# Expert rows stored in slot order and gathered by GpSimd during attention: one change to a macaron block on one Trainium2 core

## The chip, the cores and the metric

The kernel runs on one core of one Trainium2 chip. The metric is the device time of one execution in microseconds (us), lower is better. The kernel before was timed in three runs. Single stages are read from one more execution that the hardware profiler recorded.

## The reference

Three sublayers stand in a row over x, 8 batches of 256 tokens of 128 features, 2048 tokens in all:

```
x = x + 0.5 * experts(layernorm(x))
x = x + attention(layernorm(x))
x = x + 0.5 * experts(layernorm(x))          # the same weights again

experts: p = softmax(x @ Wr + br); the top 2 of 8 experts, their weights divided by their sum
         h = layernorm(relu(x @ W1[e] + b1[e])) * g1[e] + be1[e]      # 512 features
         y = layernorm(relu(h @ W2[e] + b2[e])) * g2[e] + be2[e]      # 128 features
         out[token] = sum over its 2 experts of weight * y
attention: differential and causal, 2 x 8 heads of 8 features; o is scaled by rsqrt(mean(o*o) + eps) per head
```

All of it is in float32 in the reference.

## The kernel before

Stages are named f1 (experts), at (attention) and f2 (experts). Each engine has its own program, and semaphores join them; nothing but the order in which the code is written sets the order on an engine. `SLOT_TILES` is 39 and `PAIRS` is 20.

**Routing.** In an expert stage every token is chosen by two experts. VectorE works out for every (token, choice) its slot in an order sorted by expert (`posf`, and as an integer `posi`, a column for each choice k and token tile t at `k * TT + t`), and for every slot of the 39 tiles of 128 slots the token whose row belongs there (`slot_u`) and the row of the scratch `y_scratch` to which the result goes (`dest_u`). `dest_u` is the token's own place, so that the two results of a token stand at fixed rows behind `YBASE`; slots without a token go to spare rows behind them.

**The expert loop.** Tiles go in pairs. For each pair GpSimd gathers two tiles of normed rows with an indirect DMA each (`gather`, line 308), TensorE turns them (`turn_x`, line 578) and multiplies (`hidden`, line 586), ScalarE applies ReLU (`wide`, line 429), TensorE turns the result (line 595), ScalarE copies it (line 451), TensorE multiplies again (`second`, line 604), VectorE scales and normalises (lines 807 to 833) and ScalarE writes the finished tile to `yo` (`finish`, line 444), of which there are two halves, used in turn. GpSimd scatters each tile of `yo` to `y_scratch` (`store`, line 315). PE, ACT and DVE run pairs 2 to 15 of the 20 in a hardware loop of two pairs; GpSimd's part is written out: the gathers of pair p + 4, then the stores of pair p - 1.

**The seam.** In `moe_sync` SyncE waits for all stores of the stage and then loads the two rows of every token with plain DMAs, 256 KB for a batch, into `yk` (line 296), all eight batches, each token's rows at `yk[:, t, k]`. TensorE meanwhile runs matmuls without use, `keep_warm(47)` at the head of `att_tensor` and `keep_warm(18)` in turn 0.

**Attention.** `turn(t)` on each engine holds four stages of four batches: A, normalisation, projection and splitting of batch t; B, row maxima of batch t - 1; C, exponentials and values of batch t - 2; D, output of batch t - 3. In stage A VectorE takes statistics (line 1268), GpSimd raises the variance to the power -1/2 (`ars`, line 953, the short power), VectorE normalises (line 1281), and after projection splits q and k into three bf16 parts (from line 1291). In stage D GpSimd raises the mean squares to -1/2 (`orr`, line 959, the long power). x must hold the expert result before its statistics are taken: batches 0 and 1 are combined by VectorE in `early_combine` (line 1259), batch 0 ahead of turn 0 and batch 1 inside turn 0, between the normalisation and the splitting of batch 0; batches 2 to 7 are combined by GpSimd (`combine`, lines 935 to 946), batch t + 1 in turn t, behind the short power. A semaphore counts each load. In f2 the loads and the combination come behind the loop in the same way, then the output leaves.

## Time and profile before

| | us |
|---|---|
| median of 3 runs | 513.09 |
| lowest and highest of them | 510.8 and 514.0 |
| the profiled execution | 512.43 |
| its span in the trace | 510.7 |
| first expert loop with its first and last pairs, in the trace | about 51 to 164 |
| attention | about 170 to 345 |
| second expert loop | about 381 to 494 |

The span runs from the first to the last recorded instruction. PE is TensorE, PEld its weight loads, DVE VectorE, ACT ScalarE, POOL GpSimd and SP SyncE; SPq is SyncE's own queue of DMA issues. A row of the timeline gives start, duration, engine, line, operation, what it writes and reads, and in brackets how long the engine had been idle before it and what it waited for. "issue" means that the profile shows nothing it waited for. A transfer's time to landing counts from the start of its issue.

### The profile page before, as it was taken

How to read it: one execution, taken by the hardware profiler on the slowest of the kernel's cores; microseconds unless marked ns; L12 is line 12 of the kernel's file. 1: busy time of each engine (PE TensorE's matmuls, PEld its weight loads, DVE VectorE, ACT ScalarE, POOL GpSimd, SP SyncE). 2: the span in 40 equal slices, each digit the busy share in tenths (PEclk: the TensorE clock that was granted, in tenths of full speed). 3: DMA queues.
4: the chain of work that ended last, by engine and by line, in shares of the span. 5: the costliest groups of instructions: out<-in, count | busy, mean ns of one | idle time of the engine just before them, and what ended most of it. 6: DMA issues, size and time to landing. Idle time of an engine off the chain costs nothing.

```text
span 510.7 us, 11938 instructions
## 1 busy us (share of the span) xinstructions
PE 442.4 (87%) x3771; PEld 294.3 (58%) x3781; DVE 355.9 (70%) x1243; ACT 292.3 (57%) x587; POOL 228.5 (45%) x282
## 2 busy tenths in 40 slices
PE   8998888899998967888988997776998889998896
PEld 7653665666664435555655555445546566666654
DVE  5785476777777376887887885656835677777764
ACT  1493876566564256778778786463006656656540
POOL 8674467767734022045045022040053776776430
PEclk9988999999999997999999998896979999999999
DMA  8901111111210500000000000001011111112017
GB/s 248 308 13 31 31 40 49 46 47 46 51 27 32 162 10 1 3 2 3 3 0 0 0 3 1 1 2 82 1 34 29 48 46 48 46 51 45 27 37 242
DMA packets 13734, 24.19 MB, mean 47 GB/s; under 512 B 3466, under 2 KB 6210, under 8 KB 13443
## 3 DMA queue, kind: packets, MB, share of 16 engines
q1 hardware_dynamic: 8306, 12.93, 8.1%
q0 software_dynamic: 5392, 10.80, 7.5%
q8 instruction: 21, 0.34, 0.3%
q14 instruction: 15, 0.11, 0.1%
HBM read 15.43 MB, written 8.26 MB: 46 GB/s over the span
## 4 chain that ended last, share of the span: by engine, by line
DVE 33%; PE 29%; ACT 16%; issue 11%; DVEq 4%; DMA 3%; POOL 2%; SPq 0%; ACTq 0%; POOLq 0%
DVE st L795 9%; ACT wide L429 8%; DVE mx L1317 4%; DVE yy L810 3%; DVE st L816 3%; DVE yy L814 2%; ACT early L986 2%; DMA yk<-y_scratch 2%; PE bank L554 2%; PE bank L1101 2%; ACT wide L978 2%; PE bank L1162 2%; PE bank L1586 2%; PE bank L1123 2%; DVEq L810 2%
## 5 line engine op out<-in xcount | busy, mean ns | idle before, releaser
L308 POOL DMA_INDIRECT xg<-xn_scratch,slot_u x78 | 76.5, 981 | 73.7 <-DVE slot_u L759 36.9
L315 POOL DMA_INDIRECT y_scratch<-yo,dest_u x78 | 77.3, 990 | 58.0 <-ACT yo L444 42.1
L604 PEld LDWEIGHTS bank<-w2c,hT 128*128 128x128 f32 x624 | 73.4, 191 | 43.3 <-issue 43.3
L604 PE MATMUL bank<-w2c,hT 128*128 x624 | 78.1, 278 | 17.5 <-DVE yy L810 16.0
L586 PE MATMUL bank<-w1s,xT 128*128 x156 | 73.7, 593 | 0.6 <-ACT xT L422 0.6
L1317 DVE TENSOR_REDUCE mx<-bank 128x4 f32<-128x1024 f32 (+1 forms) x48 | 58.5, 1221 | 19.4 <-PE bank L1132 19.4
L986 ACT ACTIVATE early<-bank 128x768 f32<-128x768 f32 x64 | 51.8, 813 | 24.4 <-PE bank L1152 23.9
L795 DVE BATCH_NORM_STATS2 st<-wide 128x6 f32<-128x512 f32 x78 | 50.2, 685 | 22.2 <-ACT wide L429 20.8
L451 ACT COPY hT<-bank 128x1024 f32<-128x1024 f32 (+1 forms) x40 | 39.6, 990 | 22.0 <-PE bank L595 22.0
L595 PE MATMUL bank<-ident,wide 128*128 128x128 f32 x312 | 42.3, 278 | 6.8 <-ACT wide L429 5.9
L437 ACT ACTIVATE sd<-mv,eps_c 128x2 f32<-128x2 f32 (+1 forms) x40 | 11.8, 296 | 57.8 <-DVE mv L821 57.8
L595 PEld LDWEIGHTS bank<-ident,wide 128*128 128x128 f32 x312 | 33.6, 141 | 15.3 <-ACT wide L429 10.4
L429 ACT ACTIVATE wide<-bank 128x1024 f32<-128x1024 f32 (+1 forms) x40 | 39.4, 984 | 3.3 <-PE bank L586 3.3
L953 POOL TENSOR_TENSOR ars<-ave,neg_half 128x2 f32<-128x2 f32 x8 | 5.6, 704 | 77.5 <-DVE ave L1276 77.5
L959 POOL TENSOR_TENSOR orr<-oms,neg_half 128x16 f32<-128x16 f32 x7 | 20.4, 2909 | 39.7 <-DVE oms L1352 39.7
L586 PEld LDWEIGHTS bank<-w1s,xT 128*128 128x128 f32 x156 | 26.6, 190 | 19.4 <-issue 19.4
L978 ACT COPY wide<-bank 128x1024 bf16<-128x1024 bf16 x32 | 32.2, 1012 | 6.0 <-PE bank L1101 5.8
L810 DVE SCALAR_TENSOR_TENSOR yy<-bank,r,b2p 128x128 f32<-128x128 f32 x78 | 25.2, 351 | 12.3 <-DVE r L807 11.5
L1144 PE MATMUL bank<-mxT,sel 64*128 64x384 bf16 x128 | 22.0, 340 | 9.8 <-ACT early L986 8.1
L511 PE MATMUL bank<-iota_rep,ones 128*128 128x512 bf16 x109 | 29.3, 423 | 0.7 <-issue 0.6
L444 ACT ACTIVATE yo<-yz,r 128x128 f32<-128x128 f32 x78 | 27.1, 394 | 3.9 <-DVE yz L833 3.2
L833 DVE SCALAR_TENSOR_TENSOR yz<-yy,mv,g2b 128x128 f32<-128x128 f32 x78 | 24.0, 348 | 0.0
(288 smaller groups left out, 856.7 us busy)
## 6 DMA issues: line engine op xcount, KB each, us to landing
yk<-y_scratch SPq DMA_DIRECT2D x16, 256.0 KB, 3.2
w1s<-in_L_ffn_W_dram SPq DMA_DIRECT2D x1, 2048.0 KB, 9.8
xn_scratch<-xn SPq DMA_DIRECT2D x2, 1024.0 KB, 4.4
xg<-xn_scratch,slot_u POOLq DMA_INDIRECT x78, 2.6
y_scratch<-yo,dest_u POOLq DMA_INDIRECT x78, 2.3
out_dram<-xs SPq DMA_DIRECT2D x8, 128.0 KB, 2.3
g2b<-in_L_ffn_g_dram POOLq DMA_DIRECT2D x1, 512.0 KB, 5.6
early<-in_L_attn_Wq_dram SPq DMA_DIRECT2D x1, 64.0 KB, 15.6
```

The lines of the kernel that those rows point to most:

```text
L308: pool.indirect_dma_start(out=xg[:, u, :], out_offset=None, in_=xn_dram, in_offset=bass.IndirectOffsetOnAxis(ap=slot_u[:, n:n + 1], axis=0 ...
L315: pool.indirect_dma_start(out=y_dram, out_offset=bass.IndirectOffsetOnAxis(ap=dest_u[:, 2 * p + j:2 * p + j + 1], axis=0), in_=yo[:, p % 2 ...
L429: act.activation(hh[:, u, 0:k, :], banks[:, 1 + 2 * u:1 + 2 * u + k, :], ACT.Relu).then_inc(S["relu"], 1)
L451: act.copy(hT[:, u, 0:k, :], banks[:, 5:5 + k, :]).then_inc(S["hTc"], 1)
L586: last = pe.matmul(bank[1 + 2 * u + j][:], xT[:, u, j, :], w1s[:, bass.ds(e * FF, FF)], start=True, stop=True)
L595: last = pe.transpose(bank[5 + j][:, c * P:c * P + P], hh[:, u, j, c * P:(c + 1) * P], ident[:])
L604: last = pe.matmul(bank[7][:, j * DIM:(j + 1) * DIM], hT[:, u, j, c * P:(c + 1) * P], w2c[:, bass.ds(e * (FC * DIM) + c * DIM, DIM)], star ...
L795: last = dve.bn_stats(st1[:, u, j, :], hh[:, u, j, :])
L810: last = dve.scalar_tensor_tensor(yy[:, u, j, :], bank[7][:, j * DIM:(j + 1) * DIM], r1[:, u, j:j + 1], b2p[:, bass.ds(e * DIM, DIM)], ALU ...
L978: act.copy(dst[:, slot, :, u * P:u * P + P], src.bitcast(BF16).rearrange("p (a e) -> p a e", e=P)).then_inc(A[name + "Tc"], 1)
L986: act.activation(prob[:, g], quad[:, low:low + 2, 0:3 * P], ACT.Exp).then_inc(A["prob"], 1)
L1317: dve.tensor_reduce(mx[:, c:c + 2 * per].rearrange("p (a q) -> p q a", q=2), quad[:, low:low + 2, :].rearrange("p q (a e) -> p q a e", a=p ...
```

## The change

In the first expert stage `yo` is no longer scattered to the tokens' places. SyncE stores each pair of tiles with one plain DMA at its slots, 128 KB, and 64 KB for the last single tile. The plain loads of `yk` go. GpSimd gathers instead: `rows(b)` issues four indirect DMAs for batch b, one for each of 2 token tiles and 2 choices, with the slot numbers `posi` as the index. `rows(0)` stands behind a wait for all stores, ahead of turn 0; in turn 0 come the first short power, `rows(1)` and `rows(2)`; in turn t the four of batch t + 2, behind the powers and the combine. VectorE's `early_combine` waits for four gathers in place of one load. GpSimd's turns are written out and no loop any more. `posi` becomes unsigned, `dest_f` and `dest_u` are worked out in f2 alone, and the first warming block has 59 matmuls in place of 47. The second expert stage moves its data as before, with the semaphores of its loads renamed.

GpSimd from the last gather of the first expert loop into turn 1 of attention, before (brackets name the semaphore waited for: `f1_yf` finished tiles, `at_var` the variance of a batch, `f1_yld0` rows of an even batch, `at_xn` its normalisation):

```order
L308 DMA xg<-xn_scratch,slot_u 128x128 [waits f1_xTp]
L315 DMA y_scratch<-yo,dest_u 9248x128 [waits f1_yf] x11
L953 TENSOR_TENSOR ars<-ave,neg_half 128x2 [waits at_var] x2
L946 TENSOR_TENSOR gpad<-eps_c 1x1 [waits f1_yld0,at_xn]
L935 TENSOR_TENSOR yk<-yk,gate 128x512
```

and in the changed kernel:

```order
L314 DMA xg<-xn_scratch,slot_u 128x128 [waits f1_xTp]
L950 DMA yk<-y_scratch,posi 128x128 [waits f1_yst1,f1_yst0]
L950 DMA yk<-y_scratch,posi 128x128 x3
L979 TENSOR_TENSOR ars<-ave,neg_half 128x2 [waits at_var]
L950 DMA yk<-y_scratch,posi 128x128 x4
L950 DMA yk<-y_scratch,posi 128x128 [waits f1_yld0]
L950 DMA yk<-y_scratch,posi 128x128 x3
L979 TENSOR_TENSOR ars<-ave,neg_half 128x2 [waits at_var]
L969 TENSOR_TENSOR gpad<-eps_c 1x1 [waits f1_yld0,at_xn]
L958 TENSOR_TENSOR yk<-yk,gate 128x512
```

The stores have left GpSimd. Four gathers stand ahead of the first short power, and eight between the first and the second.

VectorE in turn 0 of attention in the changed kernel, from batch 0's variance on (`at_rs` is the short power, `f1_yld1` the rows of an odd batch, `at_qkv` ScalarE's copies of q and k); apart from line numbers and the name of what the combines wait for, before has the same rows:

```order
L1305 TENSOR_SCALAR ave<-amv 128x2 [waits at_astep]
L1310 TENSOR_SCALAR axn<-xs,amv,ars 128x128 [waits at_rs]
L1310 TENSOR_SCALAR axn<-xs,amv,ars 128x128
L1288 SCALAR_TENSOR_TENSOR xs<-yk,gate,xs 128x128 [waits f1_yld1]
L1288 SCALAR_TENSOR_TENSOR xs<-yk,gate,xs 128x128
L1288 SCALAR_TENSOR_TENSOR xs<-yk,gate,xs 128x128 [waits f1_pcomb] x2
L1320 TENSOR_SCALAR hT<-hT 128x512 [waits at_qkv]
```

Nothing moved here: the second combine still stands ahead of the first splitting operation.

The diff, cut to its core:

```diff
@@ -274,30 +274,36 @@
         NMASK = 18
-        LOADED = [(0, 0), (4 * 16, 4 * 16, 0, 0)]
-
-        def loads(b, last):
-
-            ring = [sems[k][n] for k in (("f1", "f2") if last else ("f1",)) for n in ("yld0", "yld1")]
-            return ring[b % len(ring)], LOADED[last][b % len(ring)] + 16 * (b // len(ring) + 1)
-
-        def moe_sync(sp, S, first, last):
+        ROWS = 16 * 2 * TOPK
+
+        def loads(b):
+
+            ring = (sems["f2"]["yld0"], sems["f2"]["yld1"], sems["f1"]["dest"], s_ld_w2)
+            return ring[b % 4], 16 * (b // 4 + 1) + (16 if b % 4 == 3 else 0)
+
+        def moe_sync(sp, S, first):
             sp.wait_ge(S["xn"], TT)
             sp.dma_start(xn_dram.rearrange("(p t) d -> p t d", p=P), xn[:]).then_inc(S["xnst"], 16)
+            if first:
+                for p in range(PAIRS):
+                    k = min(2, SLOT_TILES - 2 * p)
+                    sp.wait_ge(S["yf"], p + 1)
+                    sp.dma_start(y_dram[2 * p * P:(2 * p + k) * P, :].rearrange("(j p) d -> p j d", p=P), yo[:, p % 2, 0:k, :]
+                                 ).then_inc(S[f"yst{p % 2}"], 16)
+                return
             sp.wait_ge(S["yst0"], 16 * PAIRS)
             sp.wait_ge(S["yst1"], 16 * (SLOT_TILES - PAIRS))
             rows_y = y_dram[YBASE:YBASE + TOPK * TOK, :].rearrange("(p a) d -> p a d", p=P)
             for b in range(BATCH):
-                loaded, full = loads(b, last)
-                if full > LOADED[last][b % len(LOADED[last])] + 16:
+                loaded, full = loads(b)
+                if b >= 4:
                     sp.wait_ge(loaded, full - 16)
                 sp.dma_start(yk[:, 2 * b:2 * b + 2].rearrange("p t k d -> p (t k) d"), rows_y[:, 4 * b:4 * b + 4, :]).then_inc(loaded, 16)
-            if last:
-                for b in range(BATCH):
-                    sp.wait_ge(S["comb"], COMBINED[b])
-                    sp.dma_start(out[b].rearrange("(u p) d -> p u d", p=P), xs[:, 2 * b:2 * b + 2, :]).then_inc(s_out, 16)
+            for b in range(BATCH):
+                sp.wait_ge(S["comb"], COMBINED[b])
+                sp.dma_start(out[b].rearrange("(u p) d -> p u d", p=P), xs[:, 2 * b:2 * b + 2, :]).then_inc(s_out, 16)
         def moe_gpsimd(pool, S, first):
             pool.wait_ge(S["xnst"], 16)
...
@@ -322,6 +328,12 @@
                 pool.wait_ge(S["xTp"], p - 1)
                 for j in tiles[p]:
                     gather(2 * p + j, 2 * (p % 2) + j)
+            if first:
+                for p in range(PAIRS - 4):
+                    pool.wait_ge(S["xTp"], p + 3)
+                    for j in tiles[p + 4]:
+                        gather(2 * p + 8 + j, 2 * (p % 2) + j)
+                return
             pool.wait_ge(S["dest"], 1)
             for p in range(PAIRS):
                 if p + 4 < PAIRS:
...
@@ -439,7 +451,7 @@
             def finish(m, u, k=2):
                 act.wait_ge(S["yz"], m + 1)
                 if not (isinstance(m, int) and m < 2):
-                    act.wait_ge(S[f"yst{u}"], (m - u) * 16)
+                    act.wait_ge(S[f"yst{u}"], (m - u) * (8 if first else 16))
                 for j in range(k):
                     last = act.activation(yo[:, u, j, :], yz[:, u, j, :], ACT.Copy, scale=r2[:, u, j:j + 1])
                 last.then_inc(S["yf"], 1)
...
@@ -767,8 +779,9 @@
                     step(ins)
                 src = dst
             ins.then_inc(S["eid"], 1)
-            step(dve.scalar_tensor_tensor(dest_f[:], slot_f[:], 0.0, spare[:], ALU.is_equal, ALU.mult))
-            dve.tensor_tensor(dest_u[:], dest_f[:], slot_f[:], ALU.add).then_inc(S["dest"], 1)
+            if not first:
+                step(dve.scalar_tensor_tensor(dest_f[:], slot_f[:], 0.0, spare[:], ALU.is_equal, ALU.mult))
+                dve.tensor_tensor(dest_u[:], dest_f[:], slot_f[:], ALU.add).then_inc(S["dest"], 1)
             dve.wait_ge(S["gexp"], 1)
             step(dve.tensor_scalar(m12[:, 0, :], gden[:], 2.0, 2.0, ALU.mult, ALU.add))
...
@@ -927,17 +940,27 @@
             return [not isinstance(t, int) or 0 <= t - k < BATCH for k in range(4)]
         def att_gpsimd(pool, S):
-            def combine(b, par):
-
-
-                hold_pool(S[f"yld{par}"], (b - par) * 8 + 16)
-                y = yk[:, bass.ds(b * 2, 2), :, :]
-                pool.tensor_tensor(y, y, gate[:, :, bass.ds(b * 2, 2)].rearrange("p k t -> p t k")[:, :, :, None].to_broadcast([P, 2, TOPK, DIM]),
+            def rows(b):
+
+                if b >= 2:
+                    pool.wait_ge(S[f"yld{b % 2}"], b // 2 * ROWS)
+                for t in (2 * b, 2 * b + 1):
+                    for k in range(TOPK):
+                        c = k * TT + t
+                        pool.indirect_dma_start(out=yk[:, t, k, :], out_offset=None, in_=y_dram[0:SLOT_TILES * P, :],
+                                                in_offset=bass.IndirectOffsetOnAxis(ap=posi[:, c:c + 1], axis=0)
+                                                ).then_inc(S[f"yld{b % 2}"], 16)
+
+            def combine(b):
+
+                hold_pool(S[f"yld{b % 2}"], b // 2 * ROWS + ROWS)
+                y = yk[:, 2 * b:2 * b + 2, :, :]
+                pool.tensor_tensor(y, y, gate[:, :, 2 * b:2 * b + 2].rearrange("p k t -> p t k")[:, :, :, None].to_broadcast([P, 2, TOPK, DIM]),
                                    ALU.mult).then_inc(S["pcomb"], 1)
                 hold_pool(S["pcomb"], b * 2 + 1)
                 pool.tensor_tensor(ysum[:], y[:, :, 0], y[:, :, 1], ALU.add).then_inc(S["pcomb"], 1)
                 hold_pool(S["pcomb"], b * 2 + 2)
-                x2 = xs[:, bass.ds(b * 2, 2), :]
+                x2 = xs[:, 2 * b:2 * b + 2, :]
                 pool.tensor_tensor(x2, x2, ysum[:], ALU.add).then_inc(S["comb"], 1)
             def hold_pool(semaphore, n):
...
@@ -945,25 +968,31 @@
                 pool.wait_ge(semaphore, n)
                 pool.tensor_tensor(gpad[:, 1:2], eps_c[0:1, :], eps_c[0:1, :], ALU.add)
-            def turn(t, par):
+            pool.wait_ge(S["yst0"], 8 * PAIRS)
+            pool.wait_ge(S["yst1"], 8 * PAIRS)
+            rows(0)
+            for t in range(BATCH + 3):
                 A_, B_, C_, D_ = stages_of(t)
                 if A_:
                     pool.wait_ge(A["var"], t + 1)
                     pool.tensor_tensor(ars[:], ave[:], neg_half[:, 0:2], ALU.pow).then_inc(A["rs"], 1)
-                if A_ and not (isinstance(t, int) and t in (0, BATCH - 1)):
+                if t == 0:
+                    rows(1)
+                if A_ and t not in (0, BATCH - 1):
                     pool.wait_ge(A["xn"], t + 1)
-                    combine(t + 1, 1 - par)
-                if D_ and not (isinstance(t, int) and t == BATCH + 2):
+                    combine(t + 1)
+                if D_ and t != BATCH + 2:
                     pool.wait_ge(A["msq"], t - 2)
                     pool.tensor_tensor(orr[:], oms[:], neg_half[:, 0:2 * HEADS], ALU.pow).then_inc(A["rms"], 1)
-                if isinstance(t, int) and t == BATCH + 1:
+                if t + 2 < BATCH:
+                    rows(t + 2)
+                if t == BATCH + 1:
                     F = sems["f2"]
                     pool.wait_ge(F["mv"], TT - 4)
                     pool.tensor_scalar(sdev[:, 0:TT - 4], mv[:, 0:TT - 4, 1], EPS, None, ALU.add).then_inc(F["sd"], 1)
                     pool.wait_ge(F["sd"], 1)
                     pool.tensor_tensor(rstd[:, 0:TT - 4], sdev[:, 0:TT - 4], neg_half[:, 0:TT - 4], ALU.pow).then_inc(F["sd"], 1)
-            turns(pool, turn)
         def att_scalar(act):
             act.activation(spad[:], eps_c[:], ACT.Exp)
...
@@ -1093,7 +1122,7 @@
             pe.wait_ge(sems["f1"]["ya"], PAIRS)
             pe.wait_ge(s_mask, NMASK)
-            keep_warm(47)
+            keep_warm(59)
             def turn8(src, u, dst):
...
@@ -1251,7 +1280,7 @@
             def early_combine(b):
                 S = sems["f1"]
-                dve.wait_ge(*loads(b, False))
+                dve.wait_ge(sems["f1"][f"yld{b}"], ROWS)
                 for k in range(TOPK):
                     for t in range(2 * b, 2 * b + 2):
                         if k:
```

## Rows read from the trace of the kernel before

**Rows 1.** The page, costliest groups: GpSimd's indirect stores.

```profile
L315 POOL DMA_INDIRECT y_scratch<-yo,dest_u x78 | 77.3, 990 | 58.0 <-ACT yo L444 42.1
```

**Rows 2.** The chain of waits, inside the first expert loop: start us, us.

```profile
129.10 1.01 ACT wide L429
...
135.18 1.01 ACT wide L429
...
140.13 1.01 ACT wide L429
```

**Rows 3.** The waits, 75 to 140 us: total us, times, longest us.

```profile
POOL y_scratch L315 <- ACT yo L444: 5.9, 6, 1.1
DVE r L807 <- issue: 5.9, 6, 1.0
...
PE bank L604 <- DVE yy L810: 5.6, 6, 1.0
```

**Rows 4.** The timeline, all engines, over the seam.

```profile
162.71 10.09 PE L1092 MATMUL bank<-iota_rep,ones 128*128 128x512 bf16 x46
...
163.42 0.40 ACT L444 ACTIVATE yo<-yz,r 128x128 f32<-128x128 f32 x1 [0.52 <-DVE yz L833]
...
164.53 0.97 POOL L315 DMA_INDIRECT y_scratch<-yo,dest_u  x1 [0.30 <-issue]
...
166.84 10.29 SPq L296 DMA_DIRECT2D yk<-y_scratch  x8
169.83 1.14 DVE L1259 SCALAR_TENSOR_TENSOR xs<-yk,gate,xs 128x128 f32<-128x128 f32 x4 [4.06 <-DMA yk<-y_scratch]
...
172.06 0.74 POOL L953 TENSOR_TENSOR ars<-ave,neg_half 128x2 f32<-128x2 f32 x1 [6.56 <-DVE ave L1276]
...
173.35 1.14 DVE L1259 SCALAR_TENSOR_TENSOR xs<-yk,gate,xs 128x128 f32<-128x128 f32 x4
...
173.50 0.44 PE L1220 MATMUL bank<-ident,axn 128*128 128x128 f32 x2 [0.69 <-DVE axn L1281]
...
176.01 3.83 PE L1092 MATMUL bank<-iota_rep,ones 128*128 128x512 bf16 x17
...
176.40 0.43 DVE L1291 TENSOR_SCALAR hT<-hT 128x512 f32<-128x512 f32 x1 [1.91 <-ACT hT L1040]
...
180.71 0.62 PE L1101 MATMUL bank<-ident,k 128*128 128x128 bf16 x8 [0.87 <-DVE q L1309]
...
181.62 0.70 POOL L953 TENSOR_TENSOR ars<-ave,neg_half 128x2 f32<-128x2 f32 x1 [8.82 <-DVE ave L1276]
```

**Rows 5.** The chain of waits over the seam, the last store.

```profile
164.53 2.23 DMA y_scratch<-yo,dest_u
```

**Rows 6.** The timeline of GpSimd in a steady turn of attention.

```profile
220.88 2.92 POOL L959 TENSOR_TENSOR orr<-oms,neg_half 128x16 f32<-128x16 f32 x1 [0.47 <-DVE oms L1352]
233.15 0.70 POOL L953 TENSOR_TENSOR ars<-ave,neg_half 128x2 f32<-128x2 f32 x1 [9.34 <-DVE ave L1276]
```

**Rows 7.** Stretches of 2 us: engines' busy time, then granted clock, DMA share, GB/s.

```profile
190.00:192.00 2.00, 0.51 (x12) 0.34 (x12) 2.00 (x4) 0.62 (x1) 0.00 (x0) 1.00 0.03 8
192.00:194.00 2.00, 0.55 (x6) 0.55 (x7) 2.00 (x8) 0.00 (x0) 0.00 (x0) 0.52 0.01 4
194.00:196.00 2.00, 1.90 (x19) 1.64 (x18) 1.82 (x10) 1.36 (x2) 0.00 (x0) 0.50 0.00 0
```

**Rows 8.** SyncE's eight stores of the output, 128 KB each (line 300).

```profile
DMA to landing us min/median/max: 1.8/2.3/3.3
```

**Rows 9.** The gathers of `xg`: the line (duration ns), two starts from the timeline.

```profile
L308 POOL DMA_INDIRECT xg<-xn_scratch,slot_u x78: 941/965/1132, 38.8 to 470.0; - x78
...
DMA to landing us min/median/max: 2.5/2.6/4.4
...
38.79 1.13 POOL L308 DMA_INDIRECT xg<-xn_scratch,slot_u  x1 [2.71 <-DVE slot_u L759]
...
42.74 0.95 POOL L308 DMA_INDIRECT xg<-xn_scratch,slot_u  x1 [0.31 <-issue]
```

More of the change, by code:

```diff
@@ L159, in build @@
         posf = sb("posf", [P, TOPK * TT])
-        posi = sb("posi", [P, TOPK * TT], I32)
-        hi_i = sb("hi_i", [P, TOPK * TT], I32)
+        posi = sb("posi", [P, TOPK * TT], U32)
+        hi_i = sb("hi_i", [P, TOPK * TT], U32)
         hi_f = sb("hi_f", [P, TOPK * TT], BF16)
@@ L731, in moe_vector @@
             step(dve.tensor_copy(posi[:], posf[:]))
-            step(dve.tensor_scalar(hi_i[:], posi[:], 7, None, ALU.arith_shift_right))
+            step(dve.tensor_scalar(hi_i[:], posi[:], 7, None, ALU.logical_shift_right))
             step(dve.tensor_copy(hi_f[:], hi_i[:]))
@@ L884, in combine_tensor @@
             for b in PE_BATCHES:
-                pe.wait_ge(*loads(b, True))
+                pe.wait_ge(*loads(b))
                 for t in (2 * b, 2 * b + 1):
@@ L894, in weigh_rows @@
             def weigh_rows(b, done):
-                dve.wait_ge(*loads(b, True))
+                dve.wait_ge(*loads(b))
                 for k in range(TOPK):
@@ L1505, in _ @@
             for k in sems:
-                moe_sync(sp, sems[k], k == list(sems)[0], k == list(sems)[-1])
+                moe_sync(sp, sems[k], k == list(sems)[0])
             sp.wait_ge(s_out, 16 * BATCH)
```

## The prediction

> **What bounds the kernel now.** I read the profile in four steps. First the costliest groups, for what the change takes from GpSimd: 78 indirect stores cost it 77.3 us over both expert loops, and 42.1 us of the time ahead of them is waiting for ScalarE's `yo` [rows 1]. Half belong to the first loop.
>
> Second the chain of waits inside the first loop, to see what paces it. Two pairs take 11.0 us: the ReLU of ScalarE (`wide`) starts at 129.10, 135.18 and 140.13, so bodies of 6.08 and 4.95 us alternate [rows 2]. GpSimd issues eight indirect transfers in those 11.0 us, at 1.29 us each (0.99 busy [rows 1] and 0.30 between two) 10.3 us, so it is nearly full; yet once in two pairs it waits about 1 us for `yo`, 5.9 us in six times [rows 3]. The waits between 75 and 140 us show no engine waiting for `xg` or for a store; those that differ from body to body are VectorE's reciprocal waiting for nothing the profile shows (the loop's head and its register loads, 5.9 us, 6 times) and TensorE behind it (5.6 us, 6 times) [rows 3]. So the loop is paced by the round through TensorE, ScalarE and VectorE, and GpSimd runs beside it.
>
> Third the timeline over the seam between loop and attention, where I expect the change to be decided. The last `yo` ends at 163.42 + 0.40 = 163.82, GpSimd stores it at 164.53, the load of `yk` starts at 166.84, and VectorE's first combine starts at 169.83; then come the first power at 172.06, the second combine at 173.35, and the splitting of q and k at 176.40 [rows 4]. The chain of waits goes by way of the last store, 2.23 us [rows 5], and the load. Nothing else can run in attention until batch 0 is combined. TensorE only runs its warming matmuls [rows 4].
>
> Fourth GpSimd's timeline in a steady turn of attention and the granted clock by stretches, for what GpSimd has free and what a longer wait does to TensorE [rows 6, 7].
>
> **The first loop: 0.** Removed from GpSimd are 39 stores. By the waits above no engine waits for them [rows 3], so the 50 us (39 x 1.29) that GpSimd gains come off nothing. SyncE, idle there, gets 20 direct stores, and ScalarE's wait before it reuses a half of `yo` looks back two pairs, 11 us, against a store of about 2.2 us. Two VectorE operations on `dest` go (0.4 us), ahead of a point where VectorE waits anyway for TensorE's sums. I cost the loop at 0; the bounds are 0 and -9 us, the latter being a rival below.
>
> **The first batch: +3.2 us.** The last pair's store now leaves SyncE directly behind `yo`, at about 163.95 instead of 164.53. The trace has no direct store of this size into the scratch; the nearest are the 128 KB stores of the output, 1.8 to 3.3 us, median 2.3, and the indirect store of the same tile, 2.23 us [rows 5, 8]. I take 2.2: landed at 166.15 (bounds 165.8 to 167.2). Before, one load of 256 KB followed at once. Now GpSimd issues four gathers of 64 KB. The nearest rows are the gathers of `xg`, of the same size and form: starts at 38.79 and, as the fourth, 42.74, so 3.95 us from the first to the fourth, and 2.5 to 4.4 us, median 2.6, from the start of one to its landing [rows 9]. With 0.25 us for the wake-up the first starts at 166.4, the fourth at 170.35, and all have landed at 172.95. The combine starts at 173.05, against 169.83: +3.2 us. Store and gather cost 9.1 us between the last `yo` and the combine, where 6.0 stood.
>
> **The second batch: +4.3 us more.** VectorE's order is unchanged: combine 0, statistics, norm, combine 1, and only then the split of q and k. Combine 1 had its data long before, since SyncE loaded all eight batches in a row. Now GpSimd does the first power before it issues batch 1. The power moves from 172.06 to 175.3 and ends at 176.0; the four gathers start at 176.1 and end their issue by 181.3; the fourth starts at 180.05 and lands at 182.65. Combine 1 (1.14 us [rows 4]) then runs from 182.75 to 183.9, and the split starts at 183.95. Before it started at 176.40, when ScalarE's copies were there; with the first delay alone that would be 179.6. So the wait costs 4.35 us more, and the seam as a whole +7.5 us. Behind the waiting combine stand the split, the pieces, the statistics of batch 1 and so the second power; behind those, TensorE's transposes of k and q, which started at 180.71 [rows 4] and now start at about 188.2. Everything in the first turns hangs on this one chain, so I see no slack that gives any of it back.
>
> **The later batches: 0.** The third batch follows the second without a wait: 181.4 to 186.5 on GpSimd. The second power, at 181.62 before [rows 4], is due at 189.1, so it is free by 2.6 us. In a steady turn GpSimd is idle from the end of the long power, 220.88 + 2.92 = 223.80, to 233.15, 9.35 us [rows 6]; four gathers at 1.27 take 5.1 of it, 4.2 are left. Each batch is asked for two turns ahead (one for batch 2), some 18 us, against 2.6 for landing. Without that cover a gather would delay the short power, and the norm behind it, by the excess.
>
> **TensorE's clock: +1.2 us.** The 12 extra warming matmuls take 12 x 0.22 (10.09 / 46 [rows 4]) = 2.6 us and end at about 175.4, before the transposes of the normed rows, due at 173.5 + 3.2 = 176.7: they cost nothing and leave a gap of 1.3 us. But the second warming block ends at 179.84 + 3.2 = 183.0, and the transposes of k start at 188.2: TensorE stands still for 5.1 us. In this trace it was busy 0.51 of 2 us in 190 to 192, and ran at 0.52 and then 0.50 of full speed (1.2 GHz) from 192 until past 196 [rows 7]. So I expect a low stretch from about 188 too. Its bounds: nothing, if it merges with the later one, or even a gain of 1.5 us should the later one vanish, and +3 us, if another 6 us run at half speed and half of them are lost. The beginning is ScalarE's copies and VectorE's maxima, which half speed hardly delays; I take 1.2. The Trainium skill says in "TensorE: Matmul & The Clock Gate" (Why this matters for your kernels) that idle gaps of TensorE between bursts send it back to half rate; by that rule the low stretch is certain and the sum stays, without it the sum would be 1.2 us lower.
>
> **Sum.** 0 + 3.2 + 4.3 + 0 + 1.2 = +8.7 us. The profiled execution took 512.43 us (span 510.7), which gives 521.1; from the median of 513.09 it is 521.8. I say 521.4. A measurement of this kernel tells about 1% from no change, 5.1 us.
>
> **Rivals.**
> 1. GpSimd was the pacemaker of the loop (not slower than before). For it: the engine is 93% taken there. Against it: no wait for its transfers, and its own wait for `yo` [rows 3]. Were it so, the eight long bodies would fall to the short one's time: 8 x (6.08 - 4.95) = 9.0 us, and 521.4 - 9.0 = 512.4 us. It decides from 3.6 us on, 0.45 per long body, when the result comes within 1%.
> 2. The second batch costs little, because gathers of `y_scratch` issue or land faster than those of `xg`, and the clock holds: 512.4 + 3.2 + 1.5 = 517.1. Against it: 78 gathers, none landed in less than 2.5 us [rows 9].
> 3. The gathers make GpSimd late for its powers. For it: they now run beside VectorE's copies and splits, which had GpSimd idle. Against it: in the loop they ran beside VectorE at 0.94 to 1.13 us [rows 9]. Were they twice as long, four would take 10.2 us, 0.85 more than is free, five turns 4.2 us: 525.6. The Trainium skill has this mechanism in "SBUF — State Buffer" (SBUF: two separate sides): GpSimd can't write descriptors while VectorE holds the port they share. By the rule each batch would be late by a VectorE operation or two; by the rows by nothing.
> 4. The clock falls and stays low through the first two turns: twice the low stretch, about 3 us more, 524.4.
>
> **Chances.** The forecast 0.68 (its own range 518.5 to 524); rival 1 0.07; rival 2 0.08; rivals 3 and 4 together 0.14; something else 0.03. The low end of the unknown costs is a store at 1.8 (-0.4), gathers at 2.5 (-0.2) and a clock that gives 1.5 back (-2.7): 518.1; the high end is gathers that land at 4.4 twice (+3.6) and 3 us of clock (+1.8): 526.8. Below 518.2 lie 0.03 of the forecast, rival 2 and most of rival 1. That makes slower 0.81, same 0.16, faster 0.03; the range of 516 to 526 takes in rivals 2 to 4 and leaves out rival 1 and the ends.
>
> **What would show it.** In the changed profile: bodies of 6.08 and 4.95 us still alternate; the first combine starts 9.1 us after the last `yo` ends; between norm and split VectorE waits some 6 us for a gather; GpSimd is idle before each short power; the clock is 0.50 somewhere in 187 to 195. The forecast is wrong if the loop gets shorter than 11.0 us for two pairs, if the second wait is missing, or if a power starts later behind its releaser than before.

## The result, and the profile after

The changed kernel takes 519.14 us (median of 10 runs, 516.36 to 520.3) against 511.15 us for the kernel before in the same comparison (10 runs, 509.39 to 514.0): a ratio of 1.0140, 95% interval 1.0112 to 1.0168, slower by 8.0 us. 521.4 had been forecast, +8.7. The profiled execution of the changed kernel took 516.71 us (span 514.9), near the lowest of its runs.

**The loop.** The page's costliest groups show GpSimd's 39 stores of the second loop that remain, and the 32 gathers that are new, where [rows 1] had 78 stores.

```profile
L321 POOL DMA_INDIRECT y_scratch<-yo,dest_u x39 | 38.5, 988 | 28.1 <-ACT yo L456 20.2
L950 POOL DMA_INDIRECT yk<-y_scratch,posi x32 | 32.8, 1024 | 36.2 <-DMA y_scratch<-yo 27.5
```

The chain of waits in the same stretch as [rows 2]: start us, us.

```profile
128.81 1.01 ACT wide L441
...
134.90 1.01 ACT wide L441
...
139.85 1.01 ACT wide L441
```

The waits, 75 to 140 us, beside [rows 3]: total us, times, longest us.

```profile
POOL xg L314 <- PE bank L590: 40.0, 12, 3.9
...
DVE r L820 <- issue: 5.9, 6, 1.0
...
PE bank L616 <- DVE yy L823: 5.7, 6, 1.0
```

The bodies are 6.09 and 4.95 us as before, and the two waits that make the long one long are unchanged. GpSimd's freed time stands in the first row: 40.0 us in 12 waits for TensorE, where it waited 5.9 us for `yo`. The loop took nothing from it. From the first `wide` to the end of the last `yo` it takes 111.12 us before and 111.33 after.

**The seam.** The timeline from the last `yo` to the transposes of k, the places of [rows 4]: start us, us, engine, line, operation, tiles, count, in brackets the idle time before and what ended it.

```profile
163.29 0.40 ACT L456 ACTIVATE yo<-yz,r 128x128 f32<-128x128 f32 x1 [0.52 <-DVE yz L846]
...
165.99 0.94 POOL L950 DMA_INDIRECT yk<-y_scratch,posi  x1 [27.51 <-DMA y_scratch<-yo]
...
172.34 1.14 DVE L1288 SCALAR_TENSOR_TENSOR xs<-yk,gate,xs 128x128 f32<-128x128 f32 x4 [6.69 <-DMA yk<-y_scratch,posi]
...
174.57 0.74 POOL L979 TENSOR_TENSOR ars<-ave,neg_half 128x2 f32<-128x2 f32 x1 [3.90 <-DVE ave L1305]
...
175.50 1.01 POOL L950 DMA_INDIRECT yk<-y_scratch,posi  x1 [0.18 <-issue]
...
181.88 1.14 DVE L1288 SCALAR_TENSOR_TENSOR xs<-yk,gate,xs 128x128 f32<-128x128 f32 x4 [5.87 <-DMA yk<-y_scratch,posi]
182.94 0.42 DVE L1320 TENSOR_SCALAR hT<-hT 128x512 f32<-128x512 f32 x1
...
187.24 1.03 PE L1130 MATMUL bank<-ident,k 128*128 128x128 bf16 x8 [4.84 <-DVE q L1338]
...
188.16 0.72 POOL L979 TENSOR_TENSOR ars<-ave,neg_half 128x2 f32<-128x2 f32 x1 [2.60 <-DVE ave L1305]
```

VectorE waits twice for a gather, 6.69 us for batch 0 and 5.87 us for batch 1, and the split of q and k stands right behind the second wait. Each ends a burst of four gathers; the bursts start at 165.99 and 175.50. The chain of waits shows the pieces of the first one, where [rows 5] had a store of 2.23 us.

```profile
163.72 1.53 DMA y_scratch<-yo
165.29 0.70 issue
...
169.73 2.52 DMA yk<-y_scratch,posi
```

SyncE's 20 direct stores land faster than its output stores of [rows 8]:

```profile
DMA to landing us min/median/max: 1.5/1.8/1.8
```

**Steady turns and clock.** GpSimd in a steady turn, as [rows 6], and below it the stretches of 2 us that answer to [rows 7]: busy time of TensorE's matmuls, its weight loads, VectorE, ScalarE and GpSimd, then the granted clock, DMA share and GB/s.

```profile
228.73 2.92 POOL L987 TENSOR_TENSOR orr<-oms,neg_half 128x16 f32<-128x16 f32 x1 [0.47 <-DVE oms L1381]
231.83 1.19 POOL L950 DMA_INDIRECT yk<-y_scratch,posi  x1 [0.18 <-issue]
...
241.11 0.72 POOL L979 TENSOR_TENSOR ars<-ave,neg_half 128x2 f32<-128x2 f32 x1 [4.17 <-DVE ave L1305]
```

```profile
186.00:188.00 2.00, 0.76 (x8) 0.76 (x9) 1.92 (x12) 0.00 (x0) 0.00 (x0) 0.74 0.14 33
188.00:190.00 2.00, 2.00 (x22) 2.00 (x21) 0.68 (x3) 1.69 (x2) 1.12 (x3) 0.50 0.00 0
```

Of GpSimd's 9.34 us [rows 6] the four gathers leave 4.17, and the long power still follows its releaser by 0.47 us. TensorE stood still for 4.84 us and fell to 0.50 of full speed (1.2 GHz) as the transposes of k began.

**Landmarks.** The first loop ended at 163.82 us before and at 163.69 after. Executions start it at different times (last section), so the kernels are compared from the end of the last `yo`. Each number is a start in the timeline less that end, from one profiled execution; "long" is the first power with 16 columns, in turn 1. The last columns hold the ratio to the kernel before with its interval, and the stretches between 180 and 330 us at half clock, read in steps of 1 us; every step below full clock counts, also one that is only partly slow.

| kernel | combine 0 | power 1 | combine 1 | split | power 2 | long | ratio [95%] | half clock, us |
|---|---|---|---|---|---|---|---|---|
| before | 6.01 | 8.24 | 9.53 | 12.58 | 17.80 | 57.06 | 1 | 192-199, 314-322 |
| after | 8.65 | 10.88 | 18.19 | 19.25 | 24.47 | 65.04 | 1.0140 [1.0112, 1.0168] | 186-191, 200-204, 217-222 |
| rows1_before_power | 8.65 | 11.99 | 13.66 | 17.76 | 23.00 | 61.60 | 1.0061 [1.0027, 1.0094] | 179-184, 200-204, 323-327 |
| combine1_behind_pieces | 8.72 | 10.95 | 19.71 | 15.35 | 22.01 | 59.90 | 1.0042 [1.0019, 1.0066] | 195-203 |
| warm_38 | 8.62 | 10.86 | 18.15 | 19.21 | 24.43 | 63.31 | 1.0101 [1.0058, 1.0143] | 196-204 |
| gathers_doubled | 8.55 | 10.79 | 18.20 | 19.26 | 24.48 | 65.24 | 1.0110 [1.0067, 1.0153] | 186-190, 200-204, 217-221 |
| before_pool_loaded | 6.79 | 9.03 | 10.30 | 13.34 | 18.57 | 57.84 | 1.0145 [1.0066, 1.0223] | 200-207 |
| slot_rows_plain_loads | 4.65 | 6.98 | 8.28 | 11.64 | 16.87 | 55.33 | 0.9967 [0.9945, 0.9990] | 192-196, 315-319 |
| combine1_late_warm_turn1 | 8.62 | 10.86 | 19.62 | 15.25 | 21.91 | 58.84 | 1.0023 [0.9995, 1.0050] | 315-327 |
| before_warm_turn1 | 5.98 | 8.21 | 9.50 | 12.54 | 17.77 | 55.84 | 0.9984 [0.9956, 1.0013] | none |
| late_warm_split_wait | 4.86 | 9.99 | 18.76 | 14.39 | 21.04 | 57.91 | 1.0013 [0.9989, 1.0037] | none |

Of the 8.0 us, combine 0 shows 2.64 (8.65 - 6.01). The split is 6.67 late (19.25 - 12.58), so the second wait adds 4.03. From split to power 2 nothing comes or goes (5.22 us in both). At the first long power the delay is 7.98; 1.3 came between, where the clock fell. From there the steady turns add nothing: at the sixth long power the delay is 7.89 (157.67 - 149.78).

The profiled pair differs by 4.3 us (516.71 - 512.43) and not by 8.0. On the traces' own time the sixth long power stands at 313.60 before and 321.36 after, 7.76 us. By the next (333.75 and 339.03) it is 5.28. Here is the clock between them, before:

```profile
316.00:318.00 2.00, 1.57 (x26) 0.98 (x26) 1.41 (x3) 0.81 (x1) 0.50 (x1) 0.50 0.03 8
```

and the same stretch after:

```profile
316.00:318.00 2.00, 1.58 (x26) 1.10 (x26) 1.28 (x3) 1.52 (x4) 0.00 (x0) 1.00 0.00 0
```

The profiled execution of before had a low stretch there and the one of after had none. Kernels without the gathers and with them had one there or a little later (315-319, 315-327, 323-327), so this pair doesn't show that the change decides it.

The rest is in the second expert loop, which the change was to leave alone. These are two starts of `wide` before:

```profile
426.20 1.00 ACT L429 ACTIVATE wide<-bank 128x1024 f32<-128x1024 f32 x1
432.28 1.01 ACT L429 ACTIVATE wide<-bank 128x1024 f32<-128x1024 f32 x1
```

and two after:

```profile
430.54 1.00 ACT L441 ACTIVATE wide<-bank 128x1024 f32<-128x1024 f32 x1
436.52 1.00 ACT L441 ACTIVATE wide<-bank 128x1024 f32<-128x1024 f32 x1
```

The long body is 6.08 us before and 5.98 after, and the second loop takes 110.59 and 109.54 us, 1.05 less. The other kernels built on the one before take 110.6; those built on the changed one take 109.5 to 109.7, except late_warm_split_wait with 110.6. Why is not known. At the end of the second loop the pair is 4.05 us apart, counted from the last `yo` of the first.

The medians measure the whole change, and the pair shows where part of the time is.

### The profile page after: what moved, and what is told of

It reads as the page before. It is cut to its first block, busy times and chain, and to the rows that moved or that the text cites. A ratio compares the mean times of both kernels' runs of the same rounds, so it can differ in the third digit from the quotient of the medians.

```text
span 514.9 us, 11931 instructions
## 1 busy us (share of the span) xinstructions
PE 443.7 (86%) x3783; PEld 295.2 (57%) x3793; DVE 355.2 (69%) x1241; ACT 292.0 (57%) x587; POOL 221.4 (43%) x275
## 4 chain that ended last, share of the span: by engine, by line
DVE 32%; PE 26%; ACT 16%; issue 11%; POOL 5%; DMA 5%; DVEq 4%; SPq 0%; ACTq 0%; POOLq 0%
DVE st L808 9%; ACT wide L441 7%; DVE mx L1346 4%; DVE yy L823 3%; DVE st L829 3%; ACT early L1015 2%; DVE yy L827 2%; ACT wide L1007 2%; PE bank L566 2%; PE bank L1130 2%; PE bank L1481 2%; DVEq L48 2%; PE bank L1191 2%; DVEq L823 2%; PE bank L1173 2%
## 5 line engine op out<-in xcount | busy, mean ns | idle before, releaser
L314 POOL DMA_INDIRECT xg<-xn_scratch,slot_u x78 | 74.9, 960 | 115.4 <-PE bank L590 60.4
L321 POOL DMA_INDIRECT y_scratch<-yo,dest_u x39 | 38.5, 988 | 28.1 <-ACT yo L456 20.2
L950 POOL DMA_INDIRECT yk<-y_scratch,posi x32 | 32.8, 1024 | 36.2 <-DMA y_scratch<-yo 27.5
```

The source lines that it names most:

```text
L314: pool.indirect_dma_start(out=xg[:, u, :], out_offset=None, in_=xn_dram, in_offset=bass.IndirectOffsetOnAxis(ap=slot_u[:, n:n + 1], axis=0 ...
L321: pool.indirect_dma_start(out=y_dram, out_offset=bass.IndirectOffsetOnAxis(ap=dest_u[:, 2 * p + j:2 * p + j + 1], axis=0), in_=yo[:, p % 2 ...
```

## The experiments

Edits are to the changed kernel unless a heading says otherwise.

**1. rows1_before_power.** GpSimd issues batch 1 directly behind batch 0, ahead of the first power.

```diff
             rows(0)
+            rows(1)
             for t in range(BATCH + 3):
...
-                if t == 0:
-                    rows(1)
```

> The changed kernel with the gathers of batch 1 issued ahead of the first short power. My theory (the second wait of VectorE costs what the gathers of batch 1 are issued late, since split stands behind it): eight gathers are issued in a row from 2.3 us behind the last yo, the first power starts 1 to 1.5 us later than in the changed kernel (about 12.3 us behind the last yo), the split starts about 4.2 us earlier (some 15 us behind the last yo in place of 19.25), and the time falls by 4 to 5 us: ratio to the kernel before 1.005 (1.002 to 1.008). Rival (the first batch's store and gather is the whole loss, the second wait is covered elsewhere): the later power adds 1.3 us, ratio 1.016 to 1.018.

The timeline of the experiment:

```profile
179.33 1.18 DVE L1287 SCALAR_TENSOR_TENSOR xs<-yk,gate,xs 128x128 f32<-128x128 f32 x4 [0.21 <-DMA yk<-y_scratch,posi]
...
180.07 2.93 PE L1254 MATMUL bank<-wqkvo,axT 128*128 128x384 f32 x4 [0.46 <-ACT axT L1050]
...
183.43 0.43 DVE L1319 TENSOR_SCALAR hT<-hT 128x512 f32<-128x512 f32 x1 [2.93 <-ACT hT L1068]
```

The same execution in stretches of 2 us, clock in the third column from the end:

```profile
180.00:182.00 2.00, 1.93 (x3) 1.17 (x4) 0.50 (x2) 0.26 (x2) 1.70 (x2) 0.50 0.24 66
```

The wait for batch 1 falls from 5.87 to 0.21 us and the power is 1.11 us later (11.99 against 10.88), as the theory wants. But the split comes at 17.76 and not near 15. It now waits for ScalarE's copies of the projection, whose matmuls took 2.93 us; the same four took 1.56 in the changed kernel. TensorE had fallen to half clock just as they came. That is a cost outside the sum, 1.4 us. The other 1.3 us were an error of the expectation: the split stands 4.3 us behind the power in the kernel before and 4.4 in experiment 2, so a power at 12.0 puts it near 16.3 and not 15. The whole gains 4.0 us in the ratio (1.0140 to 1.0061 of 511); the second wait is a real term.

**2. combine1_behind_pieces.** VectorE does combine 1 behind the split and pieces of batch 0.

```diff
-                if isinstance(t, int) and t == 0:
-                    early_combine(1)
...
                 if A_:
                     pieces(t)
+                if isinstance(t, int) and t == 0:
+                    early_combine(1)
```

> The changed kernel with VectorE's combine of batch 1 moved behind the pieces of batch 0 (ahead of batch 1's statistics), GpSimd's order unchanged. My theory: the split no longer waits for the gathers of batch 1 and starts 4.0 us earlier relative to the last yo (15.2 in place of 19.25 us), the transposes of k as much; the combine then runs without a wait, the second power starts 2.8 us earlier; ratio 1.006 (1.002 to 1.009). Rival (batch 1's own chain, gathers to second power, sets the turn): the second power and with it the rest gain only the 1 us between landing and use, ratio 1.012 to 1.014.

The timeline of the experiment:

```profile
180.67 0.43 DVE L1320 TENSOR_SCALAR hT<-hT 128x512 f32<-128x512 f32 x1 [2.95 <-ACT hT L1069]
...
185.03 1.12 DVE L1288 SCALAR_TENSOR_TENSOR xs<-yk,gate,xs 128x128 f32<-128x128 f32 x4
...
185.17 0.62 PE L1130 MATMUL bank<-ident,k 128*128 128x128 bf16 x8 [1.06 <-DVE q L1338]
```

The split moves from 19.25 to 15.35, 3.90 us earlier, and combine 1 has no wait left. The transposes of k start 1.06 us behind TensorE's warming block and take 0.62 us, not 1.03. Power 2 gains 2.46 us of the 3.90, since combine 1 and the statistics now stand behind the pieces; the long power gains 5.14 us, more than the split, as the low stretch at 187 us is gone too. The rival, that batch 1's own chain sets the turn, would have shown 1 us at the second power and behind it, and a ratio of 1.012 or more. It falls. The split was what the first turns hung on.

**3. warm_38.** The second warming block is longer and covers TensorE's gap.

```diff
-keep_warm(18)
+keep_warm(38)
```

> The changed kernel with 38 in place of 18 warming matmuls in turn 0, so that TensorE is busy through VectorE's second wait. Theory (the idle gap of 4.8 us drops the clock): granted clock 1.00 from 175 to 192 us, the first transposes of k take 0.62 in place of 1.03 us, and the first turns gain 0.4 to 1.3 us; ratio 1.012 (1.009 to 1.015), hardly to be told from 1.014 by the time alone. Rival (the clock falls for another reason): low stretch at 187 us stays, ratio 1.014.

The clock of the experiment around the transposes of k:

```profile
186.00:188.00 2.00, 1.57 (x25) 1.40 (x26) 1.08 (x8) 1.12 (x2) 0.72 (x1) 1.00 0.00 0
```

The low stretch at 187 us is gone, the split stays (19.21), and the long power comes 1.73 us earlier, more than the 0.4 to 1.3 expected. That is what this stretch cost. In the ratio it is 2.0 us (1.0101 against 1.0140), but the intervals overlap, so the whole time alone doesn't show it.

**4. gathers_doubled.** From batch 3 on each gather is issued a second time, into `xg`, which is free by then.

```diff
+                        if b >= 3:
+                            pool.indirect_dma_start(out=xg[:, 2 * (t % 2) + k, :], ...
+                                                    ).then_inc(S[f"yld{b % 2}"], 16)
```

> The changed kernel with every gather of batches 3 to 7 issued twice (the second time into a buffer that is free in attention, counted by the same wait), so GpSimd issues 10.3 us of gathers in a turn in place of 5.1. Theory (9.35 us are free between long and short power, and the norm starts about 1.3 us behind the end of the short power for other reasons): short powers of turns 4 and 5 start about 1 us late, the norms 0 to 0.5 us, whole cost 0 to 2 us, ratio 1.014 to 1.018. Rival (gathers in attention already cost time by running beside VectorE): cost grows with them, 4 us or more, ratio above 1.021.

GpSimd's timeline in the steady turn:

```profile
241.60 0.74 POOL L987 TENSOR_TENSOR ars<-ave,neg_half 128x2 f32<-128x2 f32 x1
243.46 0.18 POOL L977 TENSOR_TENSOR gpad<-eps_c 1x1 f32<-1x1 f32 x1 [1.12 <-DVE axn L1318]
```

Eight gathers fill the 9.3 us. This short power is 78.48 us behind the last `yo`, 1.06 later than in the changed kernel (77.42), but the long powers are only 0.1 to 0.2 later: GpSimd waits 1.12 us for the normed rows where it waited 1.99 in the changed kernel, and that takes up most of the excess. The ratio is not above that of the changed kernel (1.0110 against 1.0140), and the rival wanted more than 1.021. Four gathers a turn cost nothing that these runs can tell.

**5. before_pool_loaded.** An edit of the kernel before: two more short powers per pair on GpSimd in the first loop.

```diff
+                if first:
+                    for c in (4 * p, 4 * p + 2):
+                        pool.tensor_tensor(idle_c[:, c:c + 2], ones[:, 0:2], neg_half[:, 0:2], ALU.pow)
```

> The kernel before with two more short powers (0.7 us each, on columns nobody reads) on GpSimd per pair of the first expert loop, to measure how far GpSimd is from pacing it. Two pairs then cost GpSimd 10.3 + 3.0 = 13.3 us against the loop's 11.03. Theory (GpSimd runs beside the loop; gathers are issued some 4 us before they are needed): the loop keeps its pace until that reserve is used up, then takes GpSimd's, cost 8 x 2.3 - 4.4 = 14 us (10 to 17), ratio 1.020 to 1.033. Rival 1 of the prediction (GpSimd is already the pacemaker): 8 x 3.0 = 24 us, ratio 1.047.

The waits of the experiment, 75 to 140 us:

```profile
PE bank L582 <- DMA xg<-xn_scratch,slot_u: 4.8, 5, 1.6
...
POOL y_scratch L316 <- ACT yo L448: 0.2, 1, 0.2
```

and its chain of waits:

```profile
83.84 1.01 ACT wide L433
...
89.94 1.01 ACT wide L433
...
94.89 1.01 ACT wide L433
```

With the powers GpSimd needs 12.98 us for two pairs, and its wait for `yo` is gone (0.2 us in place of 5.9). Yet the bodies at 94.89 us are still 6.10 and 4.95 us, and they keep to 6.07 and 4.96 until 111.99. The first turning matmul that waits for `xg`:

```profile
109.33 0.33 PE L582 MATMUL bank<-ident,xg 128*128 128x128 f32 x1 [0.81 <-DMA xg<-xn_scratch,slot_u]
```

It comes 58 us behind the first `wide` (51.61). From the first `wide` to the last `yo` the loop took 118.9 us, 7.8 more than the 111.1 of before; the ratio of 1.0145 [1.0066, 1.0223] says 7.4. TensorE also ran at half clock from 118 to 122 us, and what that adds was not measured. A pacemaker would have cost the 24 us of its expectation, from the first body on. My own 10 to 17 us missed as well: GpSimd runs further ahead of TensorE than I had counted, and lives on that lead for almost 60 us.

**6. slot_rows_plain_loads.** SyncE loads the rows of `y_scratch` in slot order by plain transfers, with 47 warming matmuls as before; GpSimd gathers nothing, so tokens get rows of other tokens.

```diff
+                rows_y = y_dram[0:TOPK * TOK, :].rearrange("(p a) d -> p a d", p=P)
+                for b in range(BATCH):
...
+                    sp.dma_start(yk[:, 2 * b:2 * b + 2].rearrange("p t k d -> p (t k) d"), rows_y[:, 4 * b:4 * b + 4, :])
...
             def rows(b):
-...
+                return
```

> The changed kernel without its gathers: SyncE stores in slot order as in the changed kernel and then loads yk by plain DMAs of 256 KB, as the kernel before does, so tokens get rows of other tokens in the first expert stage; 47 warming matmuls as before. It leaves out the gather by token. Theory (the gathers and where they stand are the whole loss; the direct stores by SyncE gain a little): the first combine starts some 5.1 us behind the last yo (6.0 before, 8.65 in the changed kernel), the split some 11.7 us, nothing else moves; ratio 0.998 (0.995 to 1.001). Rival (the direct stores or the written-out GpSimd turns cost something themselves): ratio 1.003 or more.

The timeline of the experiment:

```profile
163.93 0.33 SPq L293 DMA_DIRECT2D y_scratch<-yo  x1
...
165.54 6.55 SPq L301 DMA_DIRECT2D yk<-y_scratch  x5
168.55 1.14 DVE L1288 SCALAR_TENSOR_TENSOR xs<-yk,gate,xs 128x128 f32<-128x128 f32 x4 [2.70 <-DMA yk<-y_scratch]
```

Combine 0 comes 4.65 us behind `yo`: direct stores alone gain 1.36 us on the kernel before, of which 0.94 are left at the split (12.58 - 11.64). The ratio is 0.9967 [0.9945, 0.9990], 1.7 us. It holds the shorter second loop as well (109.57 us against 110.59), so not all of it is the stores'. They are a small gain, and the gathers lose 4.0 us at combine 0 (8.65 - 4.65), of which 2.64 remain against the kernel before.

**7 and 8. combine1_late_warm_turn1, before_warm_turn1.** The first is experiment 2 with 17 warming matmuls in turn 1, the second the kernel before with them. They separate order from clock.

```diff
                         scores(g - 1)
+                        if isinstance(t, int) and t == 1 and g in (5, 6):
+                            warm_free((5, 12)[g - 5])
```

> As combine1_behind_pieces, with 5 and 12 warming matmuls into a free bank behind the fourth and fifth scores of turn 1, where TensorE stands idle for VectorE. Theory (turn 1's idle gaps drop the clock, then the transposes of k and q and the next scores run at half speed): granted clock 1.00 from 175 to 220 us, first long power about 1 to 1.8 us earlier relative to the last yo than the 59.9 us of combine1_behind_pieces, ratio 1.0015 (0.998 to 1.004). Rival (the low stretch costs nothing, since VectorE and ScalarE set the pace there): 59.9 us again and ratio 1.004, or more if the added matmuls are in the way.

> The kernel before with the same 5 and 12 warming matmuls in turn 1. Theory: the low stretch at 192 to 199 us goes, the first long power comes 1 to 1.8 us earlier (57.06 us behind the last yo before), ratio 0.997 (0.994 to 1.000). Rival (no cost of the low stretch): 1.000.

Both run turns 0 to 2 at full clock, so the difference between them has no clock in it: the long power stands at 58.84 against 55.84, 3.0 us, of which 2.6 are there at combine 0 already. By the medians it is 3.6 us (514.45 and 510.87), with the second loop of 7 shorter by 1.0. The warming took 1.2 us off the kernel before at the long power (57.06 to 55.84) and 1.1 off experiment 2 (59.90 to 58.84), but the whole time of the kernel before with it is not told from no change (0.9984 [0.9956, 1.0013]), nor is 514.45 from the 514.63 of experiment 2.

**9. late_warm_split_wait.** As 7, and batch 0's four gathers each have a semaphore of their own, so that VectorE adds each 64 KB as it lands. The four of a batch are issued choice by choice here.

```diff
+                for k in range(TOPK):
+                    for t in (2 * b, 2 * b + 1):
+                        landed = s_g[2 * k + t][0] if b == 0 else S[f"yld{b % 2}"]
...
+                        if b == 0:
+                            dve.wait_ge(*s_g[2 * k + t])
```

> As combine1_late_warm_turn1, and VectorE's combine of batch 0 waits for each of its four gathers by itself (semaphores of the first loop's gathers, whose last counts are known), so three of its four operations run while the later gathers are still under way. Theory (the first combine is 1.14 us long, all of it behind the last landing): the first short power comes 0.8 us earlier relative to the last yo (10.1 in place of 10.9 us), ratio 0.0015 lower than combine1_late_warm_turn1, about 1.000 (0.997 to 1.003). Rival: landings come together at the end, so nothing is gained.

VectorE's combine in the experiment's timeline:

```profile
169.00 0.35 DVE L1299 SCALAR_TENSOR_TENSOR xs<-yk,gate,xs 128x128 f32<-128x128 f32 x1 [2.91 <-DMA yk<-y_scratch,posi]
...
171.49 0.61 DVE L1299 SCALAR_TENSOR_TENSOR xs<-yk,gate,xs 128x128 f32<-128x128 f32 x2 [2.14 <-DMA yk<-y_scratch,posi]
172.69 0.35 DVE L1299 SCALAR_TENSOR_TENSOR xs<-yk,gate,xs 128x128 f32<-128x128 f32 x1 [0.58 <-DMA yk<-y_scratch,posi]
```

Only the last 0.35 us stand behind the last gather, and power 1 comes 0.87 us earlier than in 7 (9.99 against 10.86). The kernel takes 512.84 us, ratio 1.0013 [0.9989, 1.0037], the best that keeps the gathers and no measurable difference from the kernel before. Its second loop was the long one of 110.6 us. No version that computes the whole reference was measurably faster than the kernel before.

## Why the prediction was right, and where it was off

**The first loop, 0: measured +0.2.** From the first `wide` to the end of the last `yo` the loop takes 111.1 us in both executions of the kernel before with the loop untouched and 111.3 in all eight with the changed stores. So the loop gained nothing and lost 0.2 us. Experiment 5 shows why nothing was to be had: with GpSimd fuller than full, the loop kept its pace for almost 60 us. Rival 1, the pacemaker, is refuted.

**The first batch, +3.2: measured +2.64.** The mechanism was right. Three of the four pieces were sized a little high: the store lands in 1.53 us, not 2.2; the four starts span 3.74 us, not 3.95; the last lands 2.52 us behind its start. The wake-up was too low: 0.70 us between landing and GpSimd's first gather, not 0.25. Its start is 2.30 us behind `yo` where 2.6 was said. From the last `yo` to the combine the prediction wrote 9.1 us, though its own times give 9.2 (173.05 - 163.82); measured are 8.65.

**The second batch, +4.3: measured +4.03.** VectorE waited 5.87 us where some 6 was said, and experiments 1 and 2, each removing that wait in its own way, give 4.0 and 5.0 us back in the ratio. Rival 2, that this wait is small, is refuted; the last gather of each burst landed 2.52 us behind its start. "No slack gives any of it back" held too: 5.22 us from split to power 2 in both kernels.

**The later batches, 0: shown** by experiment 4 and by the delay, which is 7.98 us at the first long power and 7.89 at the sixth. 4.17 us of idle time are left where 4.2 was said. Rival 3 wanted the gathers twice as long beside VectorE; the 32 of the changed kernel took 0.94 to 1.43 us, median 0.95. So whatever the rule cited from the Trainium skill's "SBUF — State Buffer" (SBUF: two separate sides) did here, it was no more than 0.5 us on a single gather, and nothing of the whole that experiment 4 could tell.

**The clock, +1.2: +1.3 in the pair** from the second power to the long one, and 1.73 by experiment 3. That the 1.3 are the clock's is argued from experiment 3, not shown by itself. The low stretch came at 187 us (188 was said), as the rule behind the prediction wanted it, and TensorE stood still for 4.84 us (5.1 was said). Its shape was nearer to rival 4: two more short stretches follow, at 200 and 217. They did not add the 3 us of that rival: the kernel before had a stretch of 7 us in the same turns, against some 14 in three.

**The sum.** The forecast of 521.4 is 2.3 us above 519.14: 0.7 from the terms (8.7 against 8.0) and the rest from the base, which I took from 512.43 and 513.09 where ten runs give 511.15. That 2.64 + 4.03 + 1.3 comes to the 8.0 us of the medians is in part luck. The three terms are read at the first long power of one pair. The prediction has no term for the second expert loop, which is 1.05 us shorter in the changed kernel. With the first loop's 0.2, the two waits and this loop, the stages come to 5.8 us; 2.2 are left, for which the sum had 1.2 of clock. More half clock in a usual run would fit. The profiled execution of the changed kernel (516.71 us) had a mean granted clock of 0.967, and all its runs at the median or above had 0.957 to 0.960. An estimate from these: 0.007 of 517 us is 3.6 us, so some 7 us more at 0.50 in place of 1. Where they lie no kept trace shows.

**Still open.** Of the 3.6 us between experiments 7 and 8, 3.0 are placed at the long power and the second loop takes 1.0 back; the difference is within what these runs can tell. Why the half-clock stretches of the last turns stand where they do was not tried, nor whether the change makes them longer. Why the second loop's long body is 0.1 us shorter stays open too.

## What to carry to other kernels

Work taken off an engine that is nearly full is worth nothing unless some engine waits for it: read the waits, not the busy share, and test it by loading that engine more. A transfer moved from a queue that runs ahead into an engine's instruction order pays in full once, at the seam where nothing else can run, and each consumer that stands in program order ahead of unrelated work (combine 1 ahead of the split) pays it again. In experiment 2 the second price went by moving one call; only then was the first, 2.6 us of store and gather, the cost of the idea.

## What the runs showed of the hardware

**The more half clock ahead of the loop, the later it starts.** The kernel before and before_warm_turn1 have the same code up to attention, yet their first `wide` of the loop starts at 52.70 and 54.57 us. The granted clock of before in two early stretches (of 4 us):

```profile
20.00:24.00 4.00, 3.61 (x10) 1.46 (x10) 3.48 (x17) 1.26 (x3) 3.48 (x9) 1.00 0.95 256
...
38.00:42.00 4.00, 3.78 (x5) 0.96 (x5) 3.27 (x18) 1.17 (x2) 2.61 (x3) 0.51 0.08 22
```

and of before_warm_turn1:

```profile
20.00:24.00 4.00, 3.54 (x5) 1.48 (x6) 3.22 (x15) 0.60 (x1) 3.35 (x10) 0.50 1.11 304
...
38.00:42.00 4.00, 4.00 (x17) 2.62 (x16) 2.13 (x13) 3.57 (x10) 0.53 (x1) 0.78 0.03 6
```

Over all eleven profiled executions the first `wide` lies between 51.37 (warm_38, low at 36-40 only) and 54.57 us (low at 19-27 and 40-44). The runs of the kernel before spread over 4.6 us, so this 3.2 us can be most of it; that was not tried.

**A gather costs GpSimd 1.25 us at the median** (0.95 and 0.30 between two; the longest took 1.43), and 64 KB landed 2.52 us from its start at the end of both bursts. SyncE's direct stores, 19 of 128 KB and one of 64 KB, landed in 1.5 to 1.8 us, against 2.2 us at the least and 2.3 at the median for GpSimd's indirect stores of 64 KB.

**Half clock fell on the chain that all waited for in experiment 1.** It made a projection of 1.56 us into one of 2.93 and took back 1.4 us of a gain that was otherwise there.
